# A decoder kernel: both narrow attentions computed by quads of heads

## What was changed

It takes the two narrow attentions out of the list of heads. Queries and keys, in f32, are split into a high and a low f16 half, stored to a DRAM scratch (`spill`) and loaded back so that each head has a group of 32 partitions that holds four pairs of halves (query high and low, against key high and low). Four heads in four row groups are a quad; a pass has 16 quads. For each quad, scores with queries on partitions are computed only for their row maxima ("peaks"), which are turned and kept as two bf16 halves ("crests"). The dots are then computed a second time with keys on partitions, and the crests and the masks are added to them by matmuls; ScalarE takes the exponential, which is at once the operand of the value product. A column of ones in the values gives the sum of each row, and the division comes after that product. The GpSimd query masking, the division of the probabilities and the turning of the probabilities are gone. A schedule in windows lays the scores of one quad beside the dots of the quad before and the value product of the one before that; scores and dots share a ring of three pairs of PSUM banks. A wait for all of this work ("border") now stands ahead of the light stage.

```diff
+def narrow_shapes():
+    near = [(max(0, t - 1) * P, min(T, t + 2) * P) for t in range(T)]
+    packs = [[(0, 0, *near[0]), (3, 2 * P, *near[3])], [(1, 0, *near[1])], [(2, 0, *near[2])]]
+    at = {0: 0, 3: 2 * P, 1: S, 2: S + 3 * P}
+    yield Narrow("self", packs, packs, [0, S, S + 3 * P, S + 6 * P], [(k, at[k], *near[k]) for k in (0, 3, 1, 2)])
+    yield Narrow("cross", [[(0, 0, 0, C), (1, C, 0, C)], [(2, 0, 0, C), (3, C, 0, C)]], [[(0, 0, 0, S)]], [0, S], [(0, 0, 0, S)])
...
+        q_quads = [v_arena[:, 4096 + 1024 * j:5120 + 1024 * j].bitcast(F16).rearrange("p (g s) -> p g s", g=4) for j in range(J)]
+        k_quads = [o_arena[:, 1024 + 1024 * j:2048 + 1024 * j].bitcast(F16).rearrange("p (g s) -> p g s", g=4) for j in range(J)]
+        o_x, o_tok = part(o_arena, 3072, [S]), part(o_arena, 3584, [T, P])
+        exps = [probs_t[:, 0:5120].rearrange("p (r n) -> p r n", r=4),
+                probs[:, :, :].rearrange("p a n -> p (a n)")[:, 0:5120].rearrange("p (r n) -> p r n", r=4)]
+        q_halves, k_halves = (hx[n][:, :].bitcast(F16).rearrange("p (a s) -> p a s", a=2) for n in range(2))
...
+        crests = xs[1][:, :, :].rearrange("p t d -> p (t d)").bitcast(BF16).rearrange("p (a s) -> p a s", a=2)
...
+        spill = nc.dram_tensor("spill", [2 * J, 2, 2, 32, 4, S], F16).ap()
...
+        misc = lane("misc", [bank[7]])
...
+        RING, sums_bank = 3, bank[6]
...
-        for st in (self_, cross):
-            for u in range(2, st.units):
-                put(base[st.name] + u - 2, 0, "queries", st, u)
-        put(0, 3, "prep", self_, 1)
-        for u in range(2):
-            put(base["cross"] + u - 2, 1, "queries", cross, u)
...
+        quads = [(st, j, g) for st in (self_, cross) for j in range(J) for g in range(4)]
+        parts_of = [st for st in (self_, cross) for j in range(J)]
+        windows = len(quads) + 2
+        span = 12.0
+        dots_in = {"self": 6, "cross": 3}
+        beside = []
+        def beside_put(w, at, *what):
+            beside.append((span * w + at, what))
+        for n, (st, j, g) in enumerate(quads):
+            items = 2 * len(st.score_packs)
+            for k in range(items):
+                beside_put(n, span * k / items, "quad score", st, n, k)
+            beside_put(n, span - 0.1, "peaks", st, n)
+            beside_put(n + 1, 2.5, "crest", st, n)
+            for k in range(dots_in[st.name]):
+                beside_put(n + 1, 4.2 + k * 7.6 / dots_in[st.name], "dots", st, n, k)
+            parts = 4 if st is self_ else 2
+            for k in range(parts):
+                beside_put(n + 2, 2.2 + k * 9.5 / parts, "sum", st, n, k)
+            if g % 2:
+                beside_put(n + 2, span - 0.05, "take sums", st, n)
+                if n < len(quads) - 1:
+                    beside_put(n + 3, 1.2, "untangle", st, n)
+            if g == 3 and n < len(quads) - 1:
+                beside_put(n + 3, 4.3, "turn out", st, j)
+                beside_put(n + 3, 7.3, "end", st, j)
+                beside_put(n + 3, 10.3, "end2", st, j)
+                if st is self_:
+                    beside_put(n + 4, 0.3, "features", cross, j)
+                    beside_put(n + 4, 1.3, "prep", cross, j)
+                elif j < J - 1:
+                    beside_put(n + 4, 0.3, "norm", light, j)
+                    beside_put(n + 4, 1.3, "features", light, j)
+                    beside_put(n + 4, 5.3, "norm2", light, j)
+                    beside_put(n + 4, 7.3, "route", light, j)
+                    beside_put(n + 5, 1.3, "normal", light, j)
+                    beside_put(n + 5, 6.3, "value", light, j)
+        for j in range(1, J):
+            beside_put(j, 1.3, "prep", self_, j)
+        order = [("prep", self_, 0)] + [what for _, what in sorted(beside, key=lambda e: e[0])]
+        ring = {}
+        ring_before = []
+        for what, st, *k in order:
+            if what in ("quad score", "dots"):
+                ring[what, *k] = len(ring_before)
+                ring_before.append(what)
...
+        order += [("border", light), ("zero", light, 0), ("zero", light, 1)]
...
+                    def spread(m):
+                        j, width = m % J, S if parts_of[m] is self_ else C
+                        sides = ((q_halves, q_quads[j], S), (k_halves, k_quads[j], width))
+                        for n, (halves, _, w) in enumerate(sides):
+                            sp.wait_ge(halves_made, 2 * m + n + 1)
+                            for g in range(4):
+                                sp.dma_start(spill[m, n, :, :, g, 0:w].rearrange("a r s -> r a s"), halves[32 * g:32 * g + 32, :, 0:w]).then_inc(halves_stored[n], 16)
+                        for n, (_, quads_, w) in enumerate(sides):
+                            sp.wait_ge(halves_stored[n], 16 * 4 * (m + 1))
+                            for r in range(4):
+                                for c in range(4):
+                                    half = (c // 2, c % 2)[n]
+                                    sp.dma_start(quads_[32 * r + 8 * c:32 * r + 8 * c + 8, :, 0:w], spill[m, n, half, 8 * r:8 * r + 8, :, 0:w]).then_inc(quads_loaded[j], 16)
...
+                    def ring_slot(*item):
+                        at = ring[item]
+                        if at >= RING:
+                            what = ring_before[at - RING]
+                            pe.wait_ge(quad_peaked if what == "quad score" else dots_exp, ring_before[:at - RING + 1].count(what))
+                        return [bank[2 * (at % RING) + h] for h in range(2)]
+                    def beyond(bk, pack):
+                        if pack == 0:
+                            return pe.matmul(bk[:, P:3 * P], ident_bf[:, :], m_win[:, 1:3, :].rearrange("p a c -> p (a c)"),
+                                             start=False, stop=True, skip_group_check=True)
+                        edges = bk[:, 0:4 * P].rearrange("p (a c) -> p a c", a=2)[:, :, 0:P]
+                        return pe.matmul(edges, ident_bf[:, :], m_win[:, 0:2, :], start=False, stop=True, skip_group_check=True)
+                    def quad_score(st, n, item):
+                        _, j, g = quads[n]
+                        if g == 0 and item == 0:
+                            pe.wait_ge(quads_loaded[j], 16 * 32 * (1 + (st is cross)))
+                            if st is cross and j == 0:
+                                pe.wait_ge(mask_ready, 1)
+                        pair, pack = divmod(item, len(st.score_packs))
+                        banks = ring_slot("quad score", n, item)
+                        for e, (t, c0, k0, k1) in enumerate(st.score_packs[pack]):
+                            for h in range(2):
+                                own = slice(32 * (2 * pair + h), 32 * (2 * pair + h) + 32)
+                                mm = pe.matmul(banks[h][:, c0:c0 + k1 - k0], q_quads[j][own, g, t * P:(t + 1) * P], k_quads[j][own, g, k0:k1],
+                                               start=(e == 0), stop=True, skip_group_check=True)
+                        for h in range(2):
+                            own = slice(32 * (2 * pair + h), 32 * (2 * pair + h) + 32)
+                            if st is cross:
+                                mm = pe.matmul(banks[h][:, 0:2 * C], neg100[own, :], mask_bf[own, j, :, :].rearrange("p a c -> p (a c)"),
+                                               start=False, stop=True, skip_group_check=True)
+                            else:
+                                mm = beyond(banks[h], pack)
+                        mm.then_inc(quad_scored, 1)
+                    def crest(st, n):
+                        pe.wait_ge(peaks_split, n + 1)
+                        bk = fill(misc, ("crest", n))
+                        for t in range(T):
+                            mm = pe.matmul(bk[:, t * P:(t + 1) * P], peaks_x[:, t, :, :].rearrange("p r n -> p (r n)"), ident_bf[:, :], start=True, stop=True)
+                        mm.then_inc(misc.ready, 1)
+                    def dots(st, n, item):
+                        _, j, g = quads[n]
+                        if item == 0:
+                            pe.wait_ge(misc.free, misc.at["crest", n])
+                        banks = ring_slot("dots", n, item)
+                        if st is cross and item == 2:
+                            if g == 0:
+                                pe.wait_ge(rest_ready, 4 * j + 4)
+                            pe.matmul(banks[0][:, :], k_rest[j][:, g, :], q_quads[j][:, g, :], start=True, stop=False)
+                            pe.matmul(banks[0][:, :], ones_own[:, :], crests[:, n % 2, :], start=False, stop=True).then_inc(dots_filled, 1)
+                            return
+                        pair, pack = divmod(item, len(st.dot_packs))
+                        tiles = st.dot_packs[pack]
+                        for e, (k, c0, q0, q1) in enumerate(tiles):
+                            for h in range(2):
```

(195 more changed lines are left out.)

374 lines of the change are left out of this document (199 added, 175 removed).

## The computation

```python
    def _L0_attn_ref(x, Wq, bq, Wk, bk, Wv, bv, Wp, bp):
        ...
        q = proj(Wq, bq)
        k = proj(Wk, bk)
        v = proj(Wv, bv)
        energy = jnp.einsum('bhqd,bhkd->bhqk', q, k)
        idx = jnp.arange(N)
        out_of_window = jnp.abs(idx[:, None] - idx[None, :]) > WINDOW
        fmin = jnp.finfo(jnp.float32).min
        energy = jnp.where(out_of_window, fmin, energy)
        scaling = jnp.sqrt(jnp.float32(E))
        att = jax.nn.softmax(energy / scaling, axis=-1)
        out = jnp.einsum('bhqk,bhkd->bhqd', att, v)
        out = out.transpose(0, 2, 1, 3).reshape(B, N, E)
        return jnp.einsum('bne,fe->bnf', out, Wp) + bp

    def _L0_xattn_ref(query_vectors, key_input_flatten, value_input_flatten, attention_mask, ...):
        ...
        q = _split_heads(query_vectors @ Wq.T + bq) * SCALE
        k = _split_heads(key_input_flatten @ Wk.T + bk)
        v = _split_heads(value_input_flatten @ Wv.T + bv)
        scores = jnp.einsum('bhqd,bhsd->bhqs', q, k)
        scores = scores + attention_mask.astype(scores.dtype)[:, None, None, :] * -100.0
        probs = jax.nn.softmax(scores, axis=-1)
        ctx = jnp.einsum('bhqs,bhsd->bhqd', probs, v)
        ...
```

## Baseline

| what | value |
|---|---|
| time, median of 3 runs | 2578.41 us (2576.3 to 2581.07) |
| span of the profiled execution | 2592.9 us |
| TensorE matmul busy | 2310.6 us (89%) |
| VectorE busy | 1537.1 us (59%) |
| ScalarE busy | 1251.7 us (48%) |
| GpSimd busy | 802.5 us (31%) |

### Its profile

How to read it: one execution, slowest core, us unless ns; L and a number is a source line. 1 busy time by engine, 2 the same in 40 slices (tenths; PEclk the granted TensorE clock), 3 DMA queues, 4 the chain that set the end, 5 groups by cost and what they waited for, 6 DMA issues and landing times.

```text
span 2592.9 us, 39362 instructions
## 1 busy us (share of the span) xinstructions
PE 2310.6 (89%) x12672; PEld 1321.4 (51%) x12672; DVE 1537.1 (59%) x4669; ACT 1251.7 (48%) x3468; POOL 802.5 (31%) x1374
## 2 busy tenths in 40 slices
PE   7999986799998889899979999867999988998998
PEld 4555554544544444445645566445545444444465
DVE  5664568545555765665556655684555557656654
ACT  4564553445454554552245655533454545545521
POOL 5553433123222322230044554321232223322300
PEclk9997997999999999999989998978999999999999
DMA  2000000010001000000030000000100010000000
GB/s 95 1 1 1 1 1 1 1 39 1 1 1 49 1 1 1 1 1 1 5 100 1 2 1 1 1 1 1 39 1 1 1 49 1 1 1 1 1 1 9
DMA packets 22677, 27.11 MB, mean 10 GB/s; under 512 B 1625, under 2 KB 18629, under 8 KB 21958
## 3 DMA queue, kind: packets, MB, share of 16 engines
q1 hardware_dynamic: 22470, 24.51, 3.0%
HBM read 23.46 MB, written 1.05 MB: 9 GB/s over the span
## 4 chain that ended last, share of the span: by engine, by line
PE 33%; DVE 8%; issue 5%; ACT 3%; POOL 1%; DMA 0%; SPq 0%; POOLq 0%; DVEq 0%; ACTq 0%
PE psum L859 7%; PE psum L815 7%; PE psum L828 6%; DVE negmax L1264 2%; PE psum L907 2%; PE psum L728 2%; PE psum L817 1%; PE psum L812 1%; PE psum L764 1%; PE psum L956 1%; ACT probs L1077 1%; DVE kp L1256 1%; ACT kp L1054 1%; DVE route L1315 1%; ACT probs_t L1086 1%
## 5 line engine op out<-in xcount | busy, mean ns | idle before, releaser
L1504 POOL TENSOR_SCALAR probs<-probs,rden 128x256 f32<-128x256 f32 (+5 forms) x1184 | 668.5, 566 | 1395.3 <-DVE rden L1277 1387.2
L1077 ACT ACTIVATE probs<-psum,negmax 128x256 f32<-128x256 f32 (+5 forms) x1184 | 639.3, 540 | 925.9 <-DVE negmax L1264 908.7
L1264 DVE TENSOR_REDUCE negmax<-psum 128x1 f32<-128x256 f32 (+5 forms) x1184 | 596.5, 505 | 358.7 <-PE psum L817 239.4
L828 PE MATMUL psum<-ident,probs 128*128 128x128 f32 x3520 | 544.4, 285 | 134.3 <-ACT probs_t L1086 54.2
L828 PEld LDWEIGHTS psum<-ident,probs 128*128 128x128 f32 x3520 | 368.8, 137 | 335.7 <-issue 207.4
L859 PE MATMUL psum<-probs_t,v_arena 128*64 128x512 f32 (+8 forms) x2432 | 416.1, 504 | 45.1 <-ACT probs_t L1086 30.2
L1272 DVE COPY probs_t<-psum 128x512 f32<-128x512 f32 (+4 forms) x512 | 300.0, 586 | 236.4 <-PE psum L828 235.4
L1086 ACT ACTIVATE probs_t<-psum 128x512 f32<-128x512 f32 (+2 forms) x576 | 291.9, 507 | 89.0 <-PE psum L828 78.7
L815 PE MATMUL psum<-v_arena,qx 128*128 128x154 f32 (+2 forms) x1024 | 316.3, 400 | 1.8 <-ACT probs L1077 1.8
L815 PE MATMUL psum<-kp,qx 128*128 128x128 f32 (+3 forms) x832 | 270.1, 417 | 16.7 <-ACT probs L1077 16.5
L1077 ACT ACTIVATION_READ_ACCUMULATOR probs<-psum,negmax 128x1 f32 x1184 | 229.3, 194 | 0.0
(11 more groups left out here) (190 smaller groups left out, 2163.6 us busy)
## 6 DMA issues: line engine op xcount, KB each, us to landing
w_b<-in_w_e SPq DMA_DIRECT2D x4, 1024.0 KB, 7.0
w_b<-in_w_qkv SPq DMA_DIRECT2D x2, 1536.0 KB, 9.9
w_a<-in_w_kv SPq DMA_DIRECT2D x2, 1024.0 KB, 5.9
x_t<-in_x_t SPq DMA_DIRECT2D x4, 256.0 KB, 2.9
x<-in_x SPq DMA_DIRECT2D x4, 256.0 KB
w_a<-in_w_kvl SPq DMA_DIRECT2D x2, 512.0 KB, 4.6
w_b<-in_w_o SPq DMA_DIRECT2D x2, 512.0 KB, 10.7
w_a<-in_w_ql SPq DMA_DIRECT2D x2, 512.0 KB, 3.7
```

Source lines behind the costliest of these rows:

```text
L828: mm = pe.transpose(bk[0:n, c:c + P], probs_of(st, ug, t)[:, k0:k0 + n], ident[:, :])
L1077: act.activation(probs_of(st, ug, st.tile(t)), score_slot(st, n)[:, 0:w], ACT.Exp, bias=negmax[:, ug % 2, t:t + 1], accum_out=den[:, ug % ...
L1264: dve.tensor_reduce(negmax[:, ug % 2, t:t + 1], score_slot(st, n)[:, 0:st.keys[st.tile(t)]], AXX, ALU.max, negate=True).then_inc(max_ready ...
L1504: pool.tensor_scalar(pr, pr, rden[:, ug % 2, t:t + 1], 1.0, ALU.mult, ALU.mult).then_inc(probs_ready.sem, 1)
```

## Measured

The edit cost 2.1% of the run time.

The changed kernel takes 2633.78 us (median of 4 runs, 2632.93 to 2635.02) beside 2579.74 us for the kernel before: 1.0212 times as long (95% interval 1.0196 to 1.0229), or 54 us slower where 226 us less were forecast.

A forecast was written before the change was run, and what follows sets the result against it. TensorE was taken to bound the narrow stages: 8 x 13.3 + 8 x 8 = 170 us a pass plus 45 allowance, 215 against 328, saving 226 us in all: 2352 us. Predicted 2350 us, range 2250 to 2450.

The forecast's parts named there:

- the price of a self quad: Self stage, TensorE: scores 1.75, dots 1.75, crests 2.2, masks 4.6 and values 2.95, in all 13.3 us a quad.
- Overlap of row groups: Narrow stages, TensorE: matmuls of a pair of heads in two row groups were assumed to overlap two deep.
- VectorE: right: Self quad: VectorE needs less than TensorE, at most 7.4 us for 5120 elements of maxima.
- Trips through DRAM: Narrow stages, each pass: 15 us for the first trip, 15 us for those ahead of the two cross sequences.
- the allowance: Each pass: 45 us laid bare, 15 first DRAM trip, 15 cross sequences' trips, 15 pipeline filling and draining at the border.
- The rival that was named as the strongest: Row groups don't overlap (128 us in all), each trip stalls 20 us or more beyond allowance: about 2640 us; slower 0.05.
- Cross quads: Cross stage: about 6 us of TensorE a quad, about 8 with the ring's turnaround; eight a pass.

## Looking back

### Why the prediction was wrong

**The main cause: TensorE ran the self stage at half clock.** The prediction summed the columns of a self quad to 13.3 us, at durations read from a kernel whose clock stood at its upper level there. In the changed kernel a self quad takes 23.1 us where nothing else shares TensorE. In the second pass TensorE is busy for 212.86 of the 219.6 us from the first quad's scores on, with the granted clock at 0.50 (1.2 GHz) all the time; the first pass has no clock record before 257 us, but the same matmul durations. Over 16 self quads that is 16 x (23.1 - 13.3) = 157 us of the 282 us by which the measured 2634 us exceeds the predicted 2352. That it is the clock was shown by adding work: with 160 more matmuls over all 128 rows the clock stood at 1.00 in most of the self stage and the kernel took 2540.21 us, against 2633.78 us without them; with the same 160 over 32 rows it stayed at 0.50 and the kernel took 2691.05 us. A quad of the first of these takes 15.1 us; less its six added matmuls (each 0.31 us ahead of the next one's start) it is 13.3 us. So the price of a self quad was right in sum for the upper clock, and the step that failed is the one that was never written: that the clock would stay where it was before. The page of the kernel before had a sign of it: in its cross stage the clock read 0.83 over 140 us, in which TensorE was busy for 137.93 us. The prediction used that line for the busy time only.

The Trainium skill, "TensorE: Matmul & The Clock Gate", section "What's actually happening", says that the throttled state is the default and that activity releases it. The trace agrees on the throttled state: the clock fell to 0.50 at 1322 us, within a wait of TensorE of 13.9 us at the start of the second pass. But it shows more than busy time to matter: 100.00 us of 100 busy with thin matmuls released nothing.

**Overlap of row groups: half right.** The prediction assumed that two heads in two row groups overlap for scores, dots and crests. Scores and dots did (a pair of dots of 384 columns takes 0.29 us at half clock). The crests did not, since a mask over all rows stood between the two. With both crests ahead of both masks, a dots item (two heads) fell from 1.82 to 1.29 us and a self quad from 23.1 to 19.7 us at half clock, and the kernel from 2634 to 2570.27 us; part of that last difference may be the clock, which rose earlier in that run. These 3.4 us a quad and the 9.8 us between 23.1 and 13.3 may not be added: each was measured from the same 23.1 us, and the 13.3 us hold the alternation too. The Trainium skill says in "TensorEngine Tiling (Array Packing)", section "Key Properties", that changing the tiling mode drains TensorE. The trace agrees: a mask of 256 columns is followed by the next mask after 0.22 us, but by a crest after 0.32 us. In the sum this was hidden. By the distance from each matmul's start to the next one's, a quad at full clock (in the kernel with 160 full matmuls, without these) spent 3.5 us on crests with the turning of the peaks, where 2.2 was put, but 4.1 on masks (4.6), 1.7 on scores and 1.2 on dots (1.75 each) and 2.7 on values (2.95).

**VectorE: right.** It was put at no more than 7.4 us a quad; busy for 28.39 of 100 us, it spends 6.6 us in 23.1. ScalarE, at 25.93 us of 100, does not bound the stage either.

**Trips through DRAM: about right.** They hold TensorE for 13.6 us at the start and 13.5 us ahead of the second cross sequence in the first pass, 13.0 and 11.7 us in the second; the allowance was 15 us for the first and 15 us for those of both cross sequences. The first score starts at 32.6 us. The rival that was named as the strongest, row groups that do not overlap and trips that stall for 20 us or more beyond the allowance, did not come true. That its 2640 us lie near the measured 2634 us is chance: the kernel ended slower for another reason.

**Cross quads: too cheap.** Eight of them were put at 8 us each, with 15 us for the trips, 79 us. From the last self quad's peaks to the last cross quad's they take 120 us in the first pass of the changed kernel and 112.5 us in the second, so 41 + 33.5, about 75 us of the miss, lie here. In the kernel with crests over all rows it is 118 and 117 us. TensorE is busy for 94.31 of those 120 us. The end of the stage, the norms, the projections of the next part and the light stage's first steps run in them, most of these in f32, and were not in the sum. What the cross stage would take at full clock throughout was not isolated and stays open: it alternates between the levels in every run.

**The rest.** The three parts, 157, 75 and some 8 us for the later first score (in the first pass 32.6 us against 13 before, less 15 allowed), make 240 of 282 us. Some 14 us more are the difference between the medians (54 us) and the profiled spans (40 us), and no trace shows them. The 28 us that are left were not taken apart. Two intervals of a pass, where a self quad shares TensorE with the ends and projections of a sequence, last 30 to 32 us instead of 23.1, but the first quad, with nothing beside it, takes 7 us: all eight take 188 us from the first score on, only 3 us more than 8 x 23.1.

In short: the change removed much work, and the gain was lost in the main because the matmuls that remained keep TensorE busy but fill too few rows: it was granted half its clock, and more matmuls over 128 rows, not more over 32, brought the clock back. With the crests alone over all 128 rows instead of 32, the weights outside their own head's rows being zeros, the kernel took 2500.35 us, 0.9677 times the kernel before. That is still 148 us above the predicted time, so the clock was not the only miss.

### What to carry to other kernels

A stage that goes from full-row matmuls to 32-row ones must be costed at both clock levels: here the same columns took 23.1 us at half clock and, less the added matmuls, 13.3 us at full clock. Where some operands can be had over 128 rows for nothing (zeros in the weights), that costs no columns, though it gives up the overlap of row groups, and here it raised the clock for everything around. Put matmuls of one row group size side by side, those of full rows together after them, and read the clock row together with the busy row; a clock that is never recorded is not a clock at full speed, so compare the duration of one known shape.

### What was not expected of the hardware

- Adding 160 full matmuls made the kernel 94 us faster; adding 160 thin ones made it 57 us slower.
- A TensorE that was busy for 212.86 of 219.6 us stayed at 0.50 throughout.
- Alternating 32-row and 128-row matmuls cost 0.53 us per dots item of two heads at half clock (1.82 against 1.29 us), though no wait shows in the profile: TensorE counts as busy throughout.
